# One graph network kernel on eight cores: the columns loaded with x, epsilon put on copies of the diagonal, the rows no longer spread by TensorE, and half of the adjacency split into rounded parts for two layers

## The chip, the cores and the metric

The kernel runs on the 8 cores of one Trainium2 chip. Each core works on one of eight graphs, and no core exchanges anything with another. The metric is the device time in microseconds (us) of the slowest core. The kernel before takes 175.82 us, the median of 3 runs (175.71 to 176.03).

## What is computed

For each graph there are 1024 nodes with 128 features (x) and a 1024x1024 matrix of weighted edges (adj). Four layers follow each other, each of this form:

```
h = relu(layernorm(x));  x = x + layer(h)
layer 0:  a = epsilon*h + adj @ h;  t = silu(rmsnorm(a @ W1 + b1) * rms_weight);  out = t @ W2 + b2
layer 1:  g = layernorm(h)*gamma + beta;  out = h + relu((adj @ g) @ W_rel + b_rel + g @ W_root)
layer 2:  out = adj @ (h @ weight) + bias
layer 3:  A = (adj != 0);  five GRU steps of h = gru(A^T @ (h @ weight_l), h);  out = h * mask
```

The hidden width of layer 0 is 512, all other widths are 128. Everything is float32. The kernel computes layer 2 as (adj @ h) @ weight.

## The kernel before

**Layout.** Nodes come in 8 tiles of 128. Nodes lie on partitions in `xb`, `ca` and `cb` (128 x 8 x 128), features lie on partitions in `ag_hi`, `h` and their like (128 x 1024). The transposed adjacency lies in `adj_raw` as 16 tiles of 128 x 512 float32: `adj_raw[:, c, m]` holds half c (0 or 1, 512 target nodes) of source tile m. A gather `adj @ h` is, for each half c, a sum over the 8 tiles m of one product of 128 x 128 by 128 x 512 in one bank of PSUM, `GATHER[c]`. In the order of steps `gather L c q` is layer L, half c, tiles 2q and 2q+1 (L446 to L461).

**Two kinds of product.** A product of plain float32 operands shows as two MATMUL records. In other places a float32 operand is split in two rounded parts (type float32r): the high part is a copy by ScalarE (ACT), the low part is the remainder, computed by VectorE (DVE) or GpSimd (POOL). The product is then three records: high by high, low by high, high by low (`product`, L403 to L411). The gathers of layers 0, 1 and 2 (L457) are of the first kind. The products with weights in layers 0 to 2 and the gates of the GRU (L407, L408, L411) are of the second kind. The GRU's gathers (L583) use an fp8 matrix `edges` of zeros and ones, made by DVE from `rows` (L936), with the state as two float16 parts.

**Order.** Each engine runs a list of steps written out by hand (`SP_ORDER`, `PE_ORDER`, `ACT_ORDER`, `DVE_ORDER`, `POOL_ORDER`), strictly in that order; semaphores join the engines. An engine that waits in one step holds all that stands behind it in its list.

**Loads.** The queue SP issues x in two halves, the 16 adjacency tiles (`cols c m`, 256 KB each, L374), the weights in four pieces (L395), `columns` (the bias columns and the mask, L385) and the 8 row tiles of adj (`rows t`, 512 KB, L381). There are 4 buffers for rows; `rows 4` to `rows 7` wait until `edge 0` to `edge 3` have been made. ACT issues three small loads: two lines (b1 and rms_weight; gamma, beta and the bias of layer 2) and epsilon, copied to 128 partitions.

**Start.** DVE clears `ca` and `h`, lines of which receive the two loads. TensorE warms up with 22 products of the identity (L421). It then spreads the lines over all partitions by multiplying with ones (`spread 0` to `spread 2`, L428 to L435, 512, 512 and 384 columns), and ACT copies the results out: `bias` (L813), `rmsrows` (L817), `affine` (L821). DVE makes `eps_ident` = epsilon times the identity (L859), after having waited for epsilon, and TensorE adds epsilon*h to the gather by 8 products of 128 columns (`eps c q`, L444).

**Layer 0.** For each node tile t: `b1 t` and `mlp1 t` (L469 to L480) into one of three banks; `square t` on ACT; `msq t` and `rms t` on POOL; `rms t` on DVE (L954), which frees the bank; `silu t` on ACT; `hidT t` turns the tile on TensorE and is split by ACT and DVE; `mlp2 v` takes two tiles; ACT adds b2 (L737), `mlpT v` turns back, and `x1 v` adds to x. From x1 the chain of layer 1's input runs for two tiles at a time: `stats`, `var`, `veps` (DVE), `norm 1` (ACT), `stats 2`, `centre`, `power` (POOL) and `affine` (DVE).

**Layers 1 to 3.** Layer 1 gathers, adds `root` and `conv`, turns (`convT`), adds x; the `fold` steps (L563) multiply GRU weights in advance. Layer 2's input comes by `scale 3` (DVE) and `relu3` (ACT). Layer 2 gathers, multiplies (`conv 2`, L543 to L545), adds x and `bl2` (POOL), and the GRU begins.

## Time and profile before

| what | value |
|---|---|
| median of 3 runs | 175.82 us |
| the profiled execution | 176.71 us |
| its span, slowest core (6) | 174.9 us |
| spans of the eight cores | 173.1 to 174.9 us |
| granted TensorE clock, mean of a core | 0.987 to 0.993 |
| TensorE busy | 164.3 us (94%) |
| DVE / ACT / POOL busy | 104.0 / 76.8 / 61.0 us |
| chain that ended last | PE 72%, DVE 7%, SP queue 6%, DMA 5% |

The span runs from the first to the last instruction of the slowest core; the profiled execution's own time holds the span and 1.8 us around it. Busy time of TensorE is not time at its peak: records overlap, and the end of a matmul is modelled. What a stream of matmuls costs is therefore read from the distance of their starts, or from the chain that ended last, which has the pieces end to end.

### The profile page before, as it was taken

What the parts mean: (1) busy time and instruction counts of PE and PEld (TensorE: products, weight loads), DVE (VectorE), ACT (ScalarE), POOL (GpSimd) and SP (SyncE); (2) the same over time, 40 slices, a digit from 0 to 9 for tenths busy, and PEclk for the clock granted to TensorE, in tenths of its full rate; (3) what the DMA queues carried; (4) which work ended last, traced back from release to release, by engine and by line L of the source; (5) the groups of instructions that cost most, each with busy time, mean ns of one, the idle gap of its engine ahead of it and who ended that gap; (6) DMA issues with size and microseconds to landing.
All of it is one profiled execution on the core that took longest, in us unless ns stands there. A gap on an engine that the chain in (4) does not pass through costs nothing.

```text
span 174.9 us, 2294 instructions; the slowest of 8 cores (173.1 to 174.9 us)
## 1 busy us (share of the span) xinstructions
PE 164.3 (94%) x732; PEld 105.7 (60%) x732; DVE 104.0 (59%) x279; ACT 76.8 (44%) x145; POOL 61.0 (35%) x87
## 2 busy tenths in 40 slices
PE   6999699998899999999999999999999999999941
PEld 6945274887744555446665765685578548665830
DVE  3702215689899678958771683376247635733694
ACT  2234337798536222310513851465156316531850
POOL 1404016234339012742344274036406612560220
PEclk9999999999999999999999999999999999999997
DMA  5779999700000340000000000000000000000003
GB/s 150 200 217 279 315 350 329 268 31 2 4 0 0 120 120 0 4 0 0 4 0 0 0 0 4 0 0 0 0 0 0 4 0 0 4 4 0 0 3 117
DMA packets 5056, 11.04 MB, mean 63 GB/s; under 512 B 818, under 2 KB 1203, under 8 KB 5044
## 3 DMA queue, kind: packets, MB, share of 16 engines
q1 hardware_dynamic: 4896, 10.89, 19.8%
q8 instruction: 6, 0.10, 0.2%
q10 hardware_dynamic: 148, 0.01, 0.1%
q14 instruction: 6, 0.05, 0.1%
HBM read 10.37 MB, written 0.52 MB: 62 GB/s over the span
## 4 chain that ended last, share of the span: by engine, by line
PE 72%; DVE 7%; SPq 6%; DMA 5%; ACT 3%; POOL 2%; issue 2%; DVEq 0%; ACTq 0%
PE bank L583 20%; PE bank L457 19%; PE bank L411 6%; PE bank L415 5%; DMA adj_raw<-in_adjT 5%; PE bank L407 5%; PE bank L408 5%; SPq L374 4%; DVE gru_work L1030 2%; POOL h_lo L1151 1%; DVE gru_work L1023 1%; PE bank L563 1%; DVE gru_work L1015 1%; SPq L395 1%; ACT gru_work L801 1%
## 5 line engine op out<-in xcount | busy, mean ns | idle before, releaser
L457 PE MATMUL bank<-adj_raw,cb 128*128 128x512 f32 x64 | 28.7, 596 | 1.5 <-DMA adj_raw<-in_adjT 1.3
L1100 POOL TENSOR_TENSOR rstd<-vareps,neghalf 128x2 f32<-128x2 f32 x20 | 14.5, 732 | 36.1 <-DVE vareps L896 18.8
L1134 POOL TENSOR_TENSOR gru_work<-gru_work,h 128x512 f32<-128x512 f32 x10 | 12.9, 1286 | 33.7 <-ACT gru_work L789 33.7
L457 PEld LDWEIGHTS bank<-adj_raw,cb 128*128 128x128 f32 x64 | 11.8, 190 | 15.3 <-issue 11.7
L583 PE MATMUL bank<-edges,gn_hi 128*128 128x512 fp8e4 x80 | 20.6, 380 | 0.2
L583 PE MATMUL bank<-edges,gn_lo 128*128 128x512 fp8e4 x80 | 20.5, 379 | 0.0
L1005 DVE SCALAR_TENSOR_TENSOR s_lo<-bank,s_hi 128x512 fp32r<-128x512 f32 x10 | 6.9, 692 | 18.6 <-ACT s_hi L769 18.6
L457 PE MATMUL bank<-adj_raw,h 128*128 128x512 f32 x32 | 14.7, 592 | 0.0
L769 ACT ACTIVATE s_hi<-bank 128x512 fp32r<-128x512 f32 x10 | 6.0, 598 | 17.6 <-PE bank L583 17.6
L407 PE MATMUL bank<-h_hi,w_hi 128*128 128x512 f32 x32 | 13.7, 427 | 0.0
L583 PEld LDWEIGHTS bank<-edges,gn_lo 128*128 128x128 f16 x80 | 7.8, 98 | 9.4
L411 PE MATMUL bank<-h_lo,w_hi 128*128 128x512 f32 x32 | 12.8, 399 | 0.4 <-POOL h_lo L1151 0.4
L1151 POOL TENSOR_TENSOR h_lo<-h,h_hi 128x512 fp32r<-128x512 f32 x10 | 12.8, 1280 | 0.8
L407 PE MATMUL bank<-s_hi,w_hi 128*128 128x512 f32 x30 | 12.8, 428 | 0.0
L583 PEld LDWEIGHTS bank<-edges,gn_hi 128*128 128x128 f16 x80 | 7.3, 98 | 9.2 <-issue 1.6
L1148 POOL TENSOR_SCALAR h_hi<-h 128x512 fp32r<-128x512 f32 x10 | 6.2, 621 | 18.3 <-DVE h L1038 12.3
L408 PE MATMUL bank<-h_hi,w_lo 128*128 128x512 f32 x32 | 12.5, 391 | 0.0
L703 ACT ACTIVATE ag_hi<-bank 128x512 fp32r<-128x512 f32 x6 | 3.6, 597 | 19.4 <-PE bank L457 19.4
L411 PE MATMUL bank<-s_lo,w_hi 128*128 128x512 f32 x30 | 11.8, 392 | 0.0
L408 PE MATMUL bank<-s_hi,w_lo 128*128 128x512 f32 x30 | 11.7, 390 | 0.0
L1030 DVE TENSOR_TENSOR gru_work<-gru_work 128x512 f32<-128x512 f32 (+1 forms) x11 | 8.0, 731 | 6.1 <-ACT gru_work L801 6.0
L941 DVE TENSOR_TENSOR ag_lo<-bank,ag_hi 128x512 fp32r<-128x512 f32 x6 | 4.2, 692 | 10.2 <-ACT ag_hi L703 10.0
(131 smaller groups left out, 329.4 us busy)
## 6 DMA issues: line engine op xcount, KB each, us to landing
adj_raw<-in_adjT SPq DMA_DIRECT2D x16, 256.0 KB, 9.4
rows<-in_adj SPq DMA_DIRECT2D x8, 512.0 KB, 10.6
gru_work<-in_weights SPq DMA_DIRECT2D x1, 704.0 KB, 14.3
xb<-in_x SPq DMA_DIRECT2D x2, 256.0 KB, 4.5
gru_work<-in_weights SPq DMA_DIRECT2D x2, 256.0 KB, 9.5
out<-xb SPq DMA_DIRECT2D x1, 256.0 KB, 2.0
out<-xb SPq DMA_DIRECT2D x2, 128.0 KB, 1.9
gru_work<-in_weights SPq DMA_DIRECT2D x1, 192.0 KB, 10.7
```

Source lines behind the costliest of these rows:

```text
L374: sp.dma_start(adj_raw[:, c, m, :], adjT[m * P:(m + 1) * P, half(c)]).then_inc(adj_in[c * KT + m], 16)
L407: pe.matmul(ps, wh, mh, start=start, stop=False)
L408: pe.matmul(ps, wl, mh, start=False, stop=False)
L411: return pe.matmul(ps, wh, ml, start=False, stop=stop)
L415: last = pe.transpose(ps[:, j * P:(j + 1) * P], source, ident[:, :])
L457: last = pe.matmul(GATHER[c][:, :], (cb, inner, cb)[layer][:, m, :], adj_raw[:, c, m, :], start=(m == 0), stop=(m == KT - 1))
L583: last = pe.matmul(P_S[c][:, :], piece[:, m, :], edges[:, m, half(c)], start=(a == 0 and m == 0 and piece is gn_hi), stop=(a == 1 and m == ...
L1005: dve.scalar_tensor_tensor(s_lo[:, half(c)], P_S[c][:, :], 1.0 / STATE_SCALE, s_hi[:, half(c)].bitcast(F32), ALU.mult, ALU.subtract).then_ ...
L1030: dve.tensor_tensor(rows_of, rows_of, r_t[:, c, within(q)], ALU.mult).then_inc(new_part_done, 1)
L1100: pool.tensor_tensor(rstd[j][:, ts], vareps[j][:, ts], neghalf[:, ts], ALU.pow).then_inc(rstd_done[j], 1)
L1134: pool.tensor_tensor(z_t[:, c, :], z_t[:, c, :], h[:, half(c)], ALU.mult).then_inc(old_part_done, 1)
L1151: pool.tensor_tensor(h_lo[:, half(c)], h[:, half(c)], h_hi[:, half(c)].bitcast(F32), ALU.subtract).then_inc(h_lo_done, 1)
```

## The change

`x_and_cols` holds the 20 bias columns and x in one buffer; the first load of x brings the columns and epsilon too, and the loads of columns and epsilon go. The spreading products, their three copies and the cleared lines go: rms_weight, and gamma, beta and the layer 2 bias, are loaded by `broadcast 0` and `broadcast 1`, each copied to 128 partitions by the DMA. b1 is loaded into two partitions by ACT.

In layer 0 the 128 columns on the diagonal are left out of the products of those tiles that hold them (`around_diagonal`). DVE makes a copy of each diagonal block with epsilon added (`eps m`), and `diag c` multiplies with those.

In layers 1 and 2 the gather of half c = 0 becomes three products of rounded parts for each tile. The adjacency's parts are made once: `adj m` on ACT (high) and on DVE (low). The parts of each layer's input are made anew: `input L p` on ACT (high) and on POOL (low), for two tiles at a time.

The orders of all engines are new; their start is shown, and the lists of layers 1 and 2 for TensorE and POOL.

```diff
 SP_ORDER = [
-    "x 0, cols 0 0, x 1, cols 0 1, cols 0 2, cols 0 3, cols 0 4, cols 0 5, weights 0, cols 0 6",
-    "cols 0 7, cols 1 0, weights 1, columns, cols 1 1, cols 1 2, cols 1 3, cols 1 4, rows 0, cols 1 5",
-    "cols 1 6, cols 1 7, weights 2, rows 1, rows 2, rows 3, weights 3, rows 4, rows 5, rows 6, rows 7",
-    "store 0, store 1 0, store 1 1",
+    "x 0, cols 0 0, x 1, cols 0 1, cols 0 2, cols 0 3, cols 0 4, cols 0 5, cols 0 6, weights 0",
+    "cols 0 7, cols 1 0, cols 1 1, cols 1 2, weights 1, cols 1 3, cols 1 4, broadcast 0, cols 1 5",
+    "cols 1 6, cols 1 7, rows 0, rows 1, rows 2, rows 3, rows 4, rows 5, rows 6, broadcast 1",
+    "weights 2, weights 3, rows 7, store 0, store 1 0, store 1 1",
 PE_ORDER = [
-    "warm 14, more 8, spread 0, spread 1, spread 2, gather 0 0 0, gather 0 0 1, eps 0 0, eps 0 1",
-    "gather 0 0 2, gather 0 0 3, gather 0 1 0, eps 1 0, b1 0, b1 1, eps 1 1, b1 2, mlp1 0, mlp1 1",
-    "mlp1 2, gather 0 1 1, gather 0 1 2, gather 0 1 3, b1 3, hidT 0, hidT 1, mlp1 3, b1 4, mlp1 4",
-    "b1 5, mlp1 5, mlp2 0, hidT 2, hidT 3, mlpT 0, b1 6, mlp1 6, b1 7, hidT 4, mlp1 7, hidT 5, mlp2 1",
-    "mlpT 1, mlp2 2, hidT 6, hidT 7, mlpT 2, mlp2 3, gather 1 0 0, mlpT 3, gather 1 1 0, fold 0",
-    "gather 1 0 1, yT 0, gather 1 1 1, gather 1 0 2, gather 1 0 3, yT 1, root 0, conv 1 0",
-    "gather 1 1 2, convT 0, gather 1 1 3, fold 1, root 1, conv 1 1, fold 2, convT 1, gather 2 1 0",
-    "gather 2 0 0, gather 2 0 1, gather 2 0 2, gather 2 0 3, gather 2 1 1, conv 2 0, gather 2 1 2",
-    "gather 2 1 3, fold 3, fold 4, h0T 0, conv 2 1, agg 0 0 0, agg 0 0 1, zh 0 0, rh 0 0, hn 0 0",
+    "warm 24, gather 0 0 0, gather 0 0 1, gather 0 0 2, diag 0, gather 0 0 3, b1 0, b1 1",
+    "gather 0 1 0, mlp1 0, mlp1 1, b1 2, mlp1 2, gather 0 1 1, b1 3, mlp1 3, gather 0 1 2, diag 1",
+    "gather 0 1 3, hidT 0, hidT 1, b1 4, b1 5, mlp1 4, mlp1 5, mlp2 0, hidT 2, hidT 3, mlpT 0, b1 6",
+    "mlp1 6, b1 7, mlp1 7, mlp2 1, hidT 4, hidT 5, mlpT 1, hidT 6, hidT 7, mlp2 2, mlp2 3, mlpT 2",
+    "mlpT 3, gather 1 1 0, gather 1 0 0, fold 0, yT 0, gather 1 1 1, gather 1 0 1, gather 1 1 2",
+    "gather 1 0 2, gather 1 0 3, root 0, yT 1, conv 1 0, gather 1 1 3, convT 0, root 1, fold 1",
+    "conv 1 1, convT 1, fold 2, fold 3, gather 2 1 0, gather 2 0 0, gather 2 0 1, gather 2 0 2",
+    "gather 2 0 3, gather 2 1 1, conv 2 0, gather 2 1 2, gather 2 1 3, fold 4, h0T 0, conv 2 1",
...
 ACT_ORDER = [
-    "lines, table 0, epsilon, norm 0 0, bias, norm 0 1, norm 0 2, weights 0, norm 0 3, gather 0 0",
+    "b1, table 0, bias, norm 0 0, norm 0 1, norm 0 2, adj 0, adj 1, adj 2, norm 0 3, weights 0",
+    "gather 0 0, adj 3, weights 1, adj 4, square 0, square 1, adj 5, square 2, silu 0, silu 1",
+    "square 3, silu 2, silu 3, gather 0 1, hidT 0, hidT 1, square 4, square 5, mlp2 0, hidT 2, silu 4",
...
 DVE_ORDER = [
-    "setup, stats 0 0, var 0 0, veps 0 0, stats 0 1, var 0 1, veps 0 1, stats 0 2, share, stats 0 3",
-    "var 0 2, var 0 3, eps, veps 0 2, bias, veps 0 3, gather 0 0, weights, edge 0, rms 0, rms 1",
-    "rms 2, edge 1, gather 0 1, hidT 0, hidT 1, rms 3, rms 4, rms 5, x1 0, hidT 2, stats 1 0, hidT 3",
+    "setup, stats 0 0, var 0 0, veps 0 0, stats 0 1, var 0 1, veps 0 1, stats 0 2, var 0 2, veps 0 2",
+    "share, eps 0, stats 0 3, eps 1, eps 2, eps 3, var 0 3, veps 0 3, bias, weights, adj 0",
+    "gather 0 0, adj 1, adj 2, adj 3, adj 4, rms 0, rms 1, eps 4, eps 5, eps 6, eps 7, adj 5, rms 2",
+    "rms 3, edge 0, edge 1, gather 0 1, hidT 0, hidT 1, edge 2, edge 3, rms 4, rms 5, x1 0, hidT 2",
...
 POOL_ORDER = [
...
+    "power 2 0, input 1 0, power 2 1, input 1 1, power 2 2, power 1 1, power 1 2, power 2 3",
+    "input 1 2, input 1 3, weights 2, weights 3, power 1 3, power 3 0, power 3 1, input 2 0",
+    "power 3 2, input 2 1, power 3 3, input 2 2, input 2 3, bl2 0, bl2 1, bl2 2, bl2 3, power 4 0",
...
+            def gather_diagonal(c):
+                pe.wait_ge(diagonal_done, (c + 1) * TC)
+                pe.wait_ge(normed[0], (c + 1) * TC)
+                for j in range(TC):
+                    m = c * TC + j
+                    pe.matmul(GATHER[c][:, j * P:(j + 1) * P], cb[:, m, :], diagonal[:, m, :],
+                              start=False, stop=False)
+            def around_diagonal(c, m):
+                j = m % TC
+                pieces = [slice(0, j * P), slice((j + 1) * P, CH)]
+                for piece in pieces:
+                    if piece.start < piece.stop:
+                        last = pe.matmul(GATHER[c][:, piece], cb[:, m, :], adj_raw[:, c, m, piece],
+                                         start=(m == 0), stop=(m == KT - 1))
+                return last
             def gather(layer, c, q):
...
+                if layer and c == 0:
+                    k = layer % 2
+                    pe.wait_ge(fn_hi_done[layer], q + 1)
+                    if layer == 1:
+                        pe.wait_ge(adj_hi_done, 2 * q + 2)
+                    for m in part_tiles(q):
+                        pe.matmul(GATHER[c][:, :], fn_hi[:, k, m, :], adjT_hi[:, m, :],
+                                  start=(m == 0), stop=False)
+                    pe.wait_ge(fn_lo_done[layer], q + 1)
+                    for m in part_tiles(q):
+                        pe.matmul(GATHER[c][:, :], fn_lo[:, k, m, :], adjT_hi[:, m, :],
+                                  start=False, stop=False)
+                    if layer == 1:
+                        pe.wait_ge(adj_lo_done, 2 * q + 2)
+                    for m in part_tiles(q):
+                        last = pe.matmul(GATHER[c][:, :], fn_hi[:, k, m, :], adjT_lo[:, m, :],
+                                         start=False, stop=(m == KT - 1))
...
+            def adj_hi(m):
+                act.wait_ge(adj_in[m], 16)
+                act.activation(adjT_hi[:, m, :], adj_raw[:, 0, m, :], ACT.Copy).then_inc(adj_hi_done, 1)
+            def input_hi(layer, p):
...
+                act.activation(fn_hi[:, layer % 2, part(p), :], src[:, part(p), :], ACT.Copy
+                               ).then_inc(fn_hi_done[layer], 1)
...
+            def add_epsilon(m):
+                c, j = divmod(m, TC)
+                dve.wait_ge(adj_in[c * KT + m], 16)
...
+                dve.scalar_tensor_tensor(diagonal[:, m, :], ident[:, :], col(EPSC),
+                                         adj_raw[:, c, m, j * P:(j + 1) * P], ALU.mult, ALU.add
+                                         ).then_inc(diagonal_done, 1)
...
+            def adj_lo(m):
+                dve.wait_ge(adj_hi_done, m + 1)
+                dve.tensor_tensor(adjT_lo[:, m, :], adj_raw[:, 0, m, :], adjT_hi[:, m, :].bitcast(F32),
+                                  ALU.subtract).then_inc(adj_lo_done, 1)
...
+            def input_lo(layer, p):
+                pool.wait_ge(fn_hi_done[layer], p + 1)
+                pool.tensor_tensor(fn_lo[:, layer % 2, part(p), :], (None, inner, cb)[layer][:, part(p), :],
+                                   fn_hi[:, layer % 2, part(p), :].bitcast(F32), ALU.subtract
+                                   ).then_inc(fn_lo_done[layer], 1)
```

Beside that: `norm 0` on ACT now releases each tile by itself, `share` is 1.0 where it was 2/128 (b1 now lies in two partitions instead of being spread), and the GRU's steps keep their work but not all of their places in the lists.

## Rows read from the trace of the kernel before

The columns of the first group are: from:to in us, length, then for PE, PEld (weight load), DVE, ACT and POOL the busy us and the number of instructions, the granted clock of TensorE (1.00 is the full 2.4 GHz), the busy share of the DMA engines, and GB/s.

**Rows 1.** The stretches of the run: busy time of each engine, TensorE clock, DMA.

```profile
0.00:10.40 10.40, 8.88 (x49) 7.84 (x50) 4.60 (x26) 3.30 (x7) 2.45 (x10) 1.00 0.63 171
10.40:31.20 20.80, 19.35 (x63) 10.36 (x62) 6.29 (x13) 8.88 (x21) 5.34 (x11) 1.00 0.98 312
31.20:47.40 16.20, 14.98 (x107) 13.31 (x106) 13.51 (x39) 13.26 (x31) 6.01 (x13) 1.00 0.19 68
47.40:68.40 21.00, 20.87 (x71) 11.19 (x70) 17.26 (x72) 8.11 (x16) 6.56 (x9) 1.00 0.17 50
68.40:86.40 18.00, 18.00 (x66) 9.66 (x65) 14.23 (x44) 4.92 (x11) 7.87 (x14) 1.00 0.00 1
86.40:172.00 85.60, 82.18 (x386) 53.30 (x384) 47.45 (x86) 38.31 (x61) 32.80 (x32) 1.00 0.01 4
```

**Rows 2.** Chain that ended last, 68 to 90 us: start, length, what.

```profile
68.40 10.30 PE bank L457 x24
```

**Rows 3.** Timeline of TensorE, 97 us: start, length, what, count.

```profile
97.21 0.39 PE L407 MATMUL bank<-s_hi,w_hi 128*128 128x512 f32 x1
...
97.90 0.39 PE L407 MATMUL bank<-h_hi,w_hi 128*128 128x512 f32 x1
```

**Rows 4.** Groups by line: the epsilon products (busy us, mean ns, idle before).

```profile
L444 PE MATMUL bank<-gn_lo,cb 128*128 128x128 f32 x16 | 2.3, 274 | 0.0
```

**Rows 5.** Timeline, first 31 us: waits for data and what arrived when.

```profile
8.30 0.30 PEld L428 LDWEIGHTS bank<-ca,ones_f 128*128 128x128 f32 x2
...
12.96 0.29 DVE L859 TENSOR_SCALAR gn_lo<-ident,cols 128x128 f32<-128x128 f32 x1 [4.91 <-DMA cols<-in_epsilon]
...
13.25 0.30 PEld L457 LDWEIGHTS bank<-adj_raw,cb 128*128 128x128 f32 x2 [0.57 <-DMA adj_raw<-in_adjT]
...
19.15 0.60 ACT L703 ACTIVATE ag_hi<-bank 128x512 fp32r<-128x512 f32 x1 [2.50 <-PE bank L457]
...
21.28 1.12 PE L457 MATMUL bank<-adj_raw,cb 128*128 128x512 f32 x2 [1.31 <-DMA adj_raw<-in_adjT]
...
30.47 0.69 DVE L936 TENSOR_SCALAR edges<-rows 128x1024 fp8e4<-128x1024 f32 x1 [1.45 <-DMA rows<-in_adj]
```

**Rows 6.** DMA issues, 17.64 to 17.88 us: the last adjacency tile, us to landing.

```profile
adj_raw<-in_adjT SPq DMA_DIRECT2D x1, 256.0 KB, 10.5
```

**Rows 7.** Timeline of TensorE, 32 us: the first product after the first layer's gather.

```profile
32.05 0.47 PE L477 MATMUL bank<-w_hi,ag_hi 128*128 128x512 f32 x1
```

**Rows 8.** Groups by line: casts, remainders and other work like the added.

```profile
L1120 POOL TENSOR_TENSOR w_lo<-gru_work,w_hi 128x384 fp32r<-128x384 f32 (+1 forms) x3 | 3.3, 1092 | 0.0
...
L826 ACT ACTIVATE w_hi<-gru_work 128x512 fp32r<-128x512 f32 (+1 forms) x4 | 2.3, 566 | 0.1
...
L699 ACT ACTIVATE cb<-cb 128x256 f32<-128x256 f32 x4 | 1.7, 414 | 3.7 <-DVE cb L912 3.7
...
L1061 DVE TENSOR_TENSOR w_lo<-gru_work,w_hi 128x512 fp32r<-128x512 f32 x1 | 0.7, 681 | 0.0
```

**Rows 9.** Timeline, 99 to 104 us: one DVE form beside GpSimd and alone.

```profile
99.94 0.69 DVE L1030 TENSOR_TENSOR gru_work<-gru_work 128x512 f32<-128x512 f32 x1 [0.79 <-ACT gru_work L801]
...
103.40 1.28 POOL L1134 TENSOR_TENSOR gru_work<-gru_work,h 128x512 f32<-128x512 f32 x1
...
103.98 1.25 DVE L1030 TENSOR_TENSOR gru_work<-gru_work 128x512 f32<-128x512 f32 x1
```

**Rows 10.** Timeline, 66.5 to 68.5 us: the end of the second layer's convolution.

```profile
66.57 0.40 PE L411 MATMUL bank<-ag_lo,w_hi 128*128 128x512 f32 x1
...
66.81 0.81 PE L563 MATMUL bank<-gru_work 128*128 128x384 f32 x2
67.00 0.69 ACT L750 ACTIVATE hid<-bank,cols 128x512 f32<-128x512 f32 x1 [1.43 <-PE bank L411]
...
67.75 0.66 PE L415 MATMUL bank<-ident,hid 128*128 128x128 f32 x4
```

**Rows 11.** Waits of the DMA queue SP: us in total, times, longest.

```profile
SPq L381 <- DVE edges L936: 39.1, 4, 25.1
```

More of the change, by code:

```diff
@@ L369, in load_x @@
             def load_x(c):
[L370 to L371 removed]
+                own = slice(C + CH, C + N) if c else slice(0, C + CH)
+                sp.dma_start(x_and_cols[:, own], x[:, own]).then_inc(x_in[c], 16)
             def load_cols(c, m):
@@ L382, in load_rows, with load_rows_of @@
                              ).then_inc(rows_in[t % ROWS], 16)
-            def load_columns():
-                sp.dma_start(cols[:, 0:16], t_in["columns"]).then_inc(columns_in, 16)
+            def load_rows_of(k):
+                dst, start, done = ((rms_b, 0, rms_in), (affine_b, H, affine_in))[k]
+                sp.dma_start(dst[:, :], t_in["lines"][start:start + (H, 3 * D)[k]].partition_broadcast(P)
+                             ).then_inc(done, 16)
             def store(c, q=None):
@@ L397, in _ @@
             run(SP_ORDER, {"x": load_x, "cols": load_cols, "rows": load_rows,
-                           "store": store, "columns": load_columns,
+                           "store": store, "broadcast": load_rows_of,
                            "weights": load_weights})
@@ L659, in _ @@
             run(PE_ORDER, {
-                "warm": keep_warm, "more": keep_warm, "spread": spread, "eps": eps_h, "gather": gather, "b1": mlp1_bias, "mlp1": mlp1,
+                "warm": keep_warm, "diag": gather_diagonal, "gather": gather, "b1": mlp1_bias, "mlp1": mlp1,
                 "hidT": hid_turn, "mlp2": mlp2, "mlpT": mlp_turn, "yT": y_turn, "root": root,
@@ L834, in _ @@
             run(ACT_ORDER, {
-                "epsilon": epsilon, "lines": load_lines, "table": table,                 "norm": norm_apply, "relu3": input_relu, "gather": agg_hi, "square": square,
+                "b1": load_b1, "table": table,                 "norm": norm_apply, "relu3": input_relu,
+                "input": input_hi, "adj": adj_hi, "gather": agg_hi, "square": square,
                 "silu": silu, "hidT": hidT_hi, "mlp2": mlp_bias, "yT": y_hi_piece, "relu": conv_relu,
```

166 lines of the change are left out of this document (72 added, 94 removed), and 77 rows, old and new, of tables (ACT_ORDER, DVE_ORDER, PE_ORDER, POOL_ORDER).

## The prediction

> **What bounds the kernel now.** I read the table of stretches first [rows 1]. From 47.4 us to 172 us TensorE is busy in 121.05 of 124.6 us at the full clock, and the longest pieces of the chain are its gathers: the chain shows 24 records of L457 end to end in 10.30 us [rows 2]. In these stretches a microsecond of products removed is a microsecond won, if what feeds TensorE keeps up. Before that it is otherwise. From 10.4 to 31.2 us the DMA engines are busy at 0.98 (312 GB/s), and TensorE waits for adjacency tiles at 13.25 and at 21.28 [rows 5]. From 31.2 to 47.4 no engine is full (TensorE 14.98, DVE 13.51, ACT 13.26 of 16.2): a chain from engine to engine for each node tile, whose start is set by the end of layer 0's gather.
>
> **Layers 1 and 2: split products.** 24 records in 10.30 us are 12 plain products: 0.858 us each [rows 2]. Three rounded products start at 97.21 and the next one at 97.90, so a rounded triple takes 0.69 us [rows 3]. Gain for a tile 0.17 us; 8 tiles in each of two layers give 16 x 0.17 = **2.7 us**. Both stand inside the full stretches.
>
> What pays for it lies on other engines. ACT: 8 copies like L826 (0.57 each, mean of two sizes) and 8 of 256 columns like L699 (0.41) make 7.8 us. DVE: 8 remainders like L1061 (0.68) make 5.4. POOL: 8 remainders of 256 columns; the only near row, L1120, mixes sizes (1.09 for 384 and 512 columns), by columns some 0.7, in all 5.6 [rows 8]. Six of the eight adjacency splits stand before 31.2 us, where ACT and DVE are busy 8.88 and 6.29 of 20.8 us; the other two take in layer 1 the place of two edges (0.75 each) that move forward. They cost nothing while those engines have room; gone, the cover would cost up to 0.69 for each late adj_lo. In layer 1 a part of the input comes to TensorE about 0.41 + 0.7 + 0.1 = 1.2 us later than before. TensorE is given `gather 1 1 q`, which needs no split, ahead of `gather 1 0 q` (1.72 us of work), and first multiplies two high parts (0.46), so 1.2 is covered. What is late next is `affine 3` with `input 1 3`: I place them some 0.2 us before their use.
>
> **Rows 9 speak against it.** DVE's L1030 takes 0.69 us by itself and 1.25 beside a POOL remainder-like operation (103.40 to 104.68); both read two operands from SBUF [rows 9]. So each of the 8 POOL remainders may hold a DVE operation by up to 0.56 us. Half of them fall in layer 1, where DVE has 17.26 busy of 21.0 us and its chain feeds TensorE: 4 x 0.56 = 2.2 us at worst. The bound below is nothing. I take nothing in the sum, as the delay has to meet a two-operand DVE step each time and the slack of a 1.72 us gather stands behind each, and make it a rival.
> The Trainium skill, "SBUF — State Buffer", section "Who interferes with whom", states it as a lock: a DVE instruction with two SBUF inputs and a GpSimd instruction that reads SBUF exclude each other for the whole instruction. By that rule the sum would lose up to the 2.2 us; the trace agrees in kind (1.25 against 0.69).
>
> **Layer 0's gather.** Removed are the spreading (the gather starts at 10.4, after a warm-up ending at 8.30), 16 records for epsilon in 2.3 us, and DVE's wait until 12.96 for epsilon, behind which the normalization of tiles 4 to 7 stood [rows 4, 5]. The diagonal blocks cost as much as they save in the big products (128 of 512 columns each, a quarter of 0.858 us). Added are 2 warm-up products, about 0.3 us.
> An earlier start gains little by itself, since data set the pace: tile `cols 0 3` is there at 13.25 in both kernels, as the bytes ahead of it are the same. Behind it stand its own three quarters (0.64), two full tiles (1.72), the diagonal (512 columns in four blocks, 0.86 by columns; the 2.3 us of 16 such records bound it at 1.15) and two full tiles (1.72): 18.2 us, where the old kernel's high copy starts at 19.15 [rows 5]. The second half follows the data: `cols 1 1` moves up by 0.26 MB, at 312 GB/s 0.85 us, from 21.2 to about 20. Before it ends TensorE does `mlp1 0` to `mlp1 3` instead of `mlp1 0` to `mlp1 2`, 0.92 more. The last tile landed at about 17.5 + 10.5 = 28.0 [rows 6]. Ahead of it `rows 0` (0.52 MB) and weights 2 (0.2 MB, which was behind it, so nothing) change places with `broadcast 0` (0.26 MB): 0.26 MB less, 0.8 us: 27.2. `diag 1` needs all four blocks of DVE, 27.6; then 0.86 for the diagonal and 1.3 for two tiles of three quarters: **29.8**, 1.4 us before the old end at 31.2. The old `mlp1 3` starts only at 32.05 [rows 7]; the new one is done by 29.8.
>
> But `gather 0 1` on DVE (the low part) is queued behind `edge 0` and `edge 1`. The second edge waited for its rows until 30.47 [rows 5], and the bytes ahead are the same within 0.07 MB. So the low part ends at about 32.0, not at 30.6, against 32.55 before. `mlp1 4` can start its high products ahead of it. In the old kernel `mlp1 5` ended at 34.8, in the new one by this working at 33.0: 1.8 us earlier, with one node tile fewer left. From there ACT, DVE and TensorE do the same work in about the same order. The gather of layer 1 starts once `mlpT 3` has been turned, in the old order it started before; that wait is 0.5 us, and 0.22 of `mlpT 3` moves ahead of it and is not lost. The full stretch starts at 45.9 instead of 47.4, with that 0.2 already done. I take **1.7 us**, ends 0.5 (the low part's 0.55 alone) and 2.6 (one node tile's 0.92 more, if TensorE is what holds the chain).
>
> **Other edits.** `broadcast 1` stands behind `rows 6`, which waits for `edge 2`: SP's waits for edges are 39.1 us in 4, so it matters what stands behind them [rows 11]. `edge 2` comes at about 34, so 0.2 MB of affine rows, and weights 2 and 3 behind them, land before 42; `centre 0` wants the first at 44, the products want the others after 50: nothing, with 2 us of margin. The loss is in `convT 1`: in the old order `fold 2` (0.65) filled the 0.69 us of ACT's relu after `conv 1 1`; TensorE idled 0.3 [rows 10]. Now nothing lies between: **0.65 us lost**. `fold 3`, moved ahead, is work moved and not added. In the GRU the same instructions run, with 82.18 of 85.6 us busy already, and the end is bound by the last chain: nothing, ends plus and minus 1 us (about a third of the 3.4 idle).
>
> **Sum.** 2.7 + 1.7 - 0.65 = 3.75. The profiled execution (176.71, a span of 174.9 and 1.8 around it) would come to 172.95. It lies 0.89 above the median of the runs, and I predict against the median: 175.82 - 3.75 = 172.07, rounded to **172.1 us**.
>
> **Rivals.**
> A. *The start gives nothing lasting*: the stretch to 47.4 is a chain and may be bound elsewhere (POOL's powers, late rows). For: no engine is full there, and DVE's list waits twice for DMA. Against: one tile fewer is left. Then 2.7 - 0.65 + 0.0 to 0.5: about 173.5.
> B. *POOL and DVE hold each other*: 2.2 us of the 3.75 goes: 174.3. For: rows 9. Against: slack of 1.72 a gather.
> C. *More*: the gates' stalls also shrink by 1 us, and the start is worth its upper end: 170.3. For: 3.4 us idle in the GRU. Against: half of it is the closing chain.
> D. *Slower: `broadcast 0` is a slow transfer*. 128 copies are read from one row of 2 KB; it stands ahead of `cols 1 5` to `cols 1 7`, and `eps 7`, `diag 1` and the end of the gather wait for these one for one. I counted 0.8 us for it; from 4.6 us on it turns the gain into a loss. At an eighth of 312 GB/s it takes 6.7, 5.9 more: 178.0. For: no transfer of this kind is in the trace but epsilon's half kilobyte, which took until 12.96. Against: the tiles issued around that one took just as long.
> E. *It doesn't do what it says*: no gain in the rounded products since new weights are loaded for each. Against: rows 3 have new weights for each product too. 174.8.
>
> **Chances.** Forecast 0.58 (own range 171.2 to 173.2), A 0.14, B 0.09, C 0.08, D 0.07, E and no change 0.04. A measurement of this kernel can tell about 0.2% (0.35 us). Faster 0.88, same 0.04, slower 0.08. The range that leaves out no more than D, the far half of B and part of C: 170.6 to 174.2.
>
> **What would show it.** In the new profile: in the chain, 24 records of rounded gathers end to end in about 5.5 us, twice, at a granted clock of 1.00; the end of layer 0's gather near 29.8 and its high copy after it; the first gather of layer 1 near 45.8; TensorE idle 0.9 us before `convT 1`; the GRU's first gather near 82.7 instead of 86.4; no wait of TensorE for POOL's input remainders above 0.3 us. A wait for `adj_raw` past 28 us would show D, DVE operations of 1.2 us beside POOL's remainders B. A GRU stretch that differs by over 1 us from 85.6, or a first layer 1 gather after 47, would make the prediction wrong.

## The result: 1.6% slower, not 2% faster

The changed kernel takes **178.64 us**, the median of 4 runs (178.09 to 180.03). The kernel before took 175.93 beside it (175.71 to 176.49, 4 runs). The ratio is 1.0161, with a 95% interval of 1.0097 to 1.0225. The forecast was 172.1 with a range to 174.2, so it missed by 6.5 us and in sign.

The profiled execution took 178.09 us, with a span of 176.3 on its slowest core (5). Its table of stretches, cut at the same steps as [rows 1] (layer 0's products, the start of layer 1's gather, of layer 2's gather, of the GRU's first gather), has these lines. The columns are those of [rows 1].

```profile
10.40:45.30 34.90, 31.39 (x172) 23.69 (x171) 25.92 (x64) 23.30 (x53) 10.72 (x21) 1.00 0.87 253
45.30:66.04 20.74, 19.96 (x78) 12.76 (x77) 19.33 (x76) 10.76 (x23) 11.16 (x15) 1.00 0.00 0
66.04:86.65 20.61, 18.41 (x71) 11.70 (x70) 13.29 (x42) 6.06 (x14) 11.59 (x17) 0.92 0.01 2
86.65:172.30 85.65, 81.81 (x382) 52.72 (x381) 46.86 (x83) 38.38 (x61) 32.97 (x32) 1.00 0.01 4
```

The start is as forecast (45.3 us where 45.8 was worked out) and layer 1 too (20.74). Layer 2 is not: it was to take 18.14 - 1.37 - 0.65 = 16.12 us, and takes **20.6**. TensorE is busy in 18.41 of these, and its granted clock is 0.92. The GRU takes 0.9 us more than it did: from its first gather to the end of VectorE's last new state 85.98 us, and 85.08 before.

**Where layer 2 lost it.** The timeline of core 5 shows first VectorE, then GpSimd, then TensorE (start, length, what, count, and in brackets the idle time ahead and what ended it):

```profile
69.42 0.60 DVE L943 TENSOR_SCALAR cb<-x_and_cols,meanvar,rstd 128x128 f32<-128x128 f32 x2 [0.34 <-POOL rstd L1136]
69.94 2.49 DVE L967 TENSOR_SCALAR edges<-rows 128x1024 fp8e4<-128x1024 f32 x4
72.35 1.02 DVE L1104 TENSOR_TENSOR w_lo<-bank,w_hi 128x384 fp32r<-128x384 f32 x2
...
70.06 3.65 POOL L1145 TENSOR_TENSOR fn_lo<-cb,fn_hi 128x256 fp32r<-128x256 f32 x2 [0.67 <-ACT fn_hi L731]
...
73.07 0.74 PE L464 MATMUL bank<-adjT_hi,fn_lo 128*128 128x512 f32 x2 [1.94 <-POOL fn_lo L1145]
...
74.62 1.06 PE L464 MATMUL bank<-adjT_hi,fn_lo 128*128 128x512 f32 x2
75.47 1.06 PE L469 MATMUL bank<-adjT_lo,fn_hi 128*128 128x512 f32 x2
```

VectorE makes `edge 4` to `edge 7` in a row from 69.94 to 72.43. GpSimd's last two remainders of layer 2's input start at 70.06, just behind. Together they take 3.65 us, and the first ends only at 73.03, 0.6 us after the last edge. TensorE waits 1.94 us for it. The chain that ended last has the same piece, and the two pairs behind it at half speed:

```profile
70.06 2.97 POOL fn_lo L1145
73.07 0.74 PE bank L464 x2
...
74.83 0.85 PE bank L464 x2
75.68 0.85 PE bank L469 x2
```

A pair of products takes 0.85 us there. On core 2, after the same wait, the starts of such pairs lie 0.46 apart:

```profile
73.19 0.72 PE L464 MATMUL bank<-adjT_hi,fn_lo 128*128 128x512 f32 x2 [1.94 <-POOL fn_lo L1145]
...
74.68 0.62 PE L464 MATMUL bank<-adjT_hi,fn_lo 128*128 128x512 f32 x2
75.14 0.62 PE L469 MATMUL bank<-adjT_lo,fn_hi 128*128 128x512 f32 x2
```

The table of stretches over 69.0 to 76.5 us names the reason. These are the lines of core 1 and of core 2; the granted clock is the number after the last bracket:

```profile
69.00:76.50 7.50, 5.56 (x18) 4.11 (x17) 3.71 (x8) 1.93 (x5) 6.96 (x10) 0.77 0.00 1
...
69.00:76.50 7.50, 5.56 (x23) 3.91 (x23) 4.20 (x10) 3.03 (x7) 6.83 (x10) 1.00 0.00 1
```

On cores 1, 4, 5 and 6 the clock fell to its lower level (1.2 GHz) for a while after the wait, and layer 2 took 20.56 to 20.61 us. On the other four it stayed at 2.4 GHz and layer 2 took 18.98 to 19.01. The slowest core is one of the first four (span 176.3; the longest of the other four has 174.8), so the metric pays 1.5 of these 1.6 us.

**Reading the runs below.** In most later executions some pairs of cores, of either kernel, ran at a lower clock, which moves the slowest core by some us, so the times in the table (changed kernel or variant, and in brackets the kernel before beside it) are medians of the executions least touched by it. Two other quantities see less of it. One is the length of each stage, read in the profile from TensorE's first product of one stage to the next; on cores at full clock it agrees within 0.05 us for layers 1 and 2 and 0.2 us for the GRU. The other is the median span over all cores of all executions. In the first comparison (edges late, fill, z first, plain) it is 176.3 for the kernel before, not the 173.8 to 174.0 of the other three, so there I don't use it.

| kernel | layer 1 | layer 2 | GRU | median core span | time (before) |
|---|---|---|---|---|---|
| before | 20.86 | 18.14 | 85.1 | 173.8 to 174.0 | 175.93 |
| changed | 20.67 | 18.99 / 20.6 | 86.0 | 175.4 | 178.64 (175.93) |
| edges late | 20.66 | 17.4 | 86.0 | 173.4 | 176.95 (178.35) |
| fill | 20.66 | 18.77 / 19.0 | 86.0 / 87.5 | 175.8 | 180.71 (178.35) |
| z first | 20.67 | 18.98 / 20.56 | 85.4 | 175.3 | 178.64 (178.35) |
| plain | 22.02 | 18.13 | 86.0 | 175.6 | 178.58 (178.35) |
| folds back | 20.09 | 17.96 | 85.4 | 172.9 | 176.31 (178.37) |
| before, 1-z first | 20.85 | 18.14 | 85.7 | 174.5 | 177.09 (178.37) |
| two edges | 20.68 | 17.78 | 86.0 | 174.0 | 177.63 (178.37) |
| edges late, z first | 20.67 | 17.38 | 85.4 | 172.8 | 175.84 (178.37) |
| edges in gaps | 20.67 | 17.03 | 85.4 | 172.6 | 175.90 (178.75) |
| gaps, folds, variance | 20.25 | 17.63 | 85.4 | 173.0 | 176.28 (178.75) |
| broadcast early | 20.67 | 18.98 / 20.56 | 86.0 | 177.6 | 181.92 (178.75) |
| gaps, fold 3 back | 20.09 | 17.61 | 85.4 | 172.3 | 175.35 (175.93) |

The GRU runs here from its first gather to the end of VectorE's last new state. (The expectations below count to TensorE's last transposes, which the changed kernel closes in one piece and the kernel before in two, so that the two kernels' numbers can't be set beside each other: 85.7 and 85.14.) Where two numbers stand, the second is that of the cores whose clock fell in layer 2 or just behind it.

### The profile page after: what moved, and what is told of

The parts are those of the page before. It is cut to its first block, busy times and chain, and to the rows that moved or that the text cites. A ratio compares the mean times of both kernels' runs of the same rounds, so it can differ in the third digit from the quotient of the medians.

```text
span 176.3 us, 2381 instructions; the slowest of 8 cores (172.3 to 176.3 us)
## 1 busy us (share of the span) xinstructions
PE 161.2 (91%) x754; PEld 109.9 (62%) x754; DVE 111.6 (63%) x292; ACT 83.6 (47%) x159; POOL 69.9 (40%) x95
## 4 chain that ended last, share of the span: by engine, by line
PE 61%; DVE 8%; DMA 7%; issue 6%; POOL 5%; SPq 5%; ACT 4%; POOLq 1%; DVEq 0%; ACTq 0%
PE bank L608 19%; DMA rms_b<-in_lines 7%; PE bank L483 7%; PE bank L420 5%; PE bank L424 5%; PE bank L416 5%; PE bank L417 5%; SPq L381 4%; PE bank L464 2%; PE bank L469 2%; POOL fn_lo L1145 2%; POOL h_lo L1193 1%; PE bank L447 1%; PE bank L460 1%; DVE gru_work L1066 1%
## 5 line engine op out<-in xcount | busy, mean ns | idle before, releaser
L1136 POOL TENSOR_TENSOR rstd<-vareps,neghalf 128x2 f32<-128x2 f32 x20 | 14.7, 742 | 23.1 <-DVE vareps L927 12.7
L608 PE MATMUL bank<-edges,gn_hi 128*128 128x512 fp8e4 x80 | 20.6, 380 | 0.1
L483 PE MATMUL bank<-adj_raw,cb 128*128 128x512 f32 x32 | 16.0, 622 | 0.7 <-DMA adj_raw<-in_adjT 0.7
L1190 POOL TENSOR_SCALAR h_hi<-h 128x512 fp32r<-128x512 f32 x10 | 6.7, 667 | 18.7 <-DVE h L1074 13.0
L1066 DVE TENSOR_TENSOR gru_work<-gru_work 128x512 f32<-128x512 f32 (+1 forms) x11 | 8.9, 819 | 6.5 <-ACT gru_work L838 6.5
L740 ACT ACTIVATE ag_hi<-bank 128x512 fp32r<-128x512 f32 x6 | 3.6, 598 | 16.2 <-PE bank L483 9.5
L844 ACT ACTIVATE gn_hi<-bank 128x512 f16<-128x512 f32 x8 | 4.8, 594 | 12.2 <-PE bank L424 12.2
L483 PEld LDWEIGHTS bank<-adj_raw,cb 128*128 128x128 f32 x32 | 6.3, 204 | 6.7 <-issue 5.9
L424 PE MATMUL bank<-ident,h 128*128 128x128 f32 x48 | 7.5, 277 | 3.2 <-DVE h L1074 3.2
```

What stands on the lines that cost most here:

```text
L424: last = pe.transpose(ps[:, j * P:(j + 1) * P], source, ident[:, :])
L483: last = pe.matmul(GATHER[c][:, :], (cb, inner, cb)[layer][:, m, :], adj_raw[:, c, m, :], start=(m == 0), stop=(m == KT - 1))
L608: last = pe.matmul(P_S[c][:, :], piece[:, m, :], edges[:, m, half(c)], start=(a == 0 and m == 0 and piece is gn_hi), stop=(a == 1 and m == ...
L1066: dve.tensor_tensor(rows_of, rows_of, r_t[:, c, within(q)], ALU.mult).then_inc(new_part_done, 1)
L1136: pool.tensor_tensor(rstd[j][:, ts], vareps[j][:, ts], neghalf[:, ts], ALU.pow).then_inc(rstd_done[j], 1)
```

## The experiments

### 1. Do the edge tiles hold GpSimd?

The changed kernel, VectorE's list:

```diff
-    "veps 3 3, scale 3 2, scale 3 3, edge 4, edge 5, edge 6, edge 7, fold 1, fold 2, gather 2 0",
+    "veps 3 3, scale 3 2, scale 3 3, fold 1, fold 2, gather 2 0, edge 4, edge 5, edge 6, edge 7",
```

> Only DVE's list changes: edge 4 to edge 7 move behind the low part of layer 2's first gather half, to where DVE waits anyway. Theory P (four edge operations in a row on DVE keep GpSimd's remainder of layer 2's input from running, TensorE idles about 2 us for it, and its clock then falls to half for some 3 us): the two remainders take about 0.75 us each instead of 3.65 together, the granted clock between 66 and 80 us is 1.00 on all cores, the GRU's first gather starts 3 to 4 us earlier than in the changed kernel (near 83 instead of 86.8), and the time falls from 178.6 by about 3.5 to 175. Rival Q (the split input is late by its own length: a copy on ACT and a remainder on POOL behind each relu, whatever the edges do): less than 1 us is won and TensorE still waits for the remainder by more than 1 us.

GpSimd's two remainders by themselves (core 1), and what TensorE still waited for:

```profile
69.48 0.74 POOL L1145 TENSOR_TENSOR fn_lo<-cb,fn_hi 128x256 fp32r<-128x256 f32 x1 [0.68 <-ACT fn_hi L731]
70.42 0.74 POOL L1145 TENSOR_TENSOR fn_lo<-cb,fn_hi 128x256 fp32r<-128x256 f32 x1 [0.20 <-ACT fn_hi L731]
...
74.13 2.70 DVE L967 TENSOR_SCALAR edges<-rows 128x1024 fp8e4<-128x1024 f32 x4
...
80.77 0.66 PE L424 MATMUL bank<-ident,ca 128*128 128x128 f32 x4 [0.76 <-DVE ca L943]
```

0.74 in place of 2.97, no wait for a remainder, and no core lost its clock in layer 2: 17.4 us on all eight. The same four edge tiles only moved in one list. The new wait of 0.76 is for `scale 4`, which now stands behind them. The time came to 176.95 us and not to the expected 175. Five cores of the profiled execution have spans of 172.0 to 173.4, but cores 5 and 7 (174.7 and 174.9) lost their clock in layer 0, of which experiment 5 has the cause, and core 0 (174.8) began layer 1 late, at 46.9.

Half of the edge tiles then show how the price grows. **Two edges** puts them where the kernel before had them:

```diff
-    "veps 3 3, scale 3 2, scale 3 3, edge 4, edge 5, edge 6, edge 7, fold 1, fold 2, gather 2 0",
+    "veps 3 3, scale 3 2, scale 3 3, edge 4, edge 5, fold 1, fold 2, gather 2 0, edge 6, edge 7",
```

> The changed kernel with VectorE's edge tiles where the kernel before had them: 4 and 5 ahead of fold 1, 6 and 7 behind the remainder of layer 2's first half. If an edge tile holds GpSimd's remainder for as long as it runs: the first late remainder takes about 1.5 us in place of 2.97, TensorE's wait for it falls from 1.94 to some 0.5 us, no core falls to half clock, and layer 2 takes 17.4 to 17.7 on all cores. If the hold is paid once whatever the number of edge tiles: the wait stays near 1.9 and four cores fall to half clock again.

```profile
70.28 2.45 POOL L1145 TENSOR_TENSOR fn_lo<-cb,fn_hi 128x256 fp32r<-128x256 f32 x2 [0.67 <-ACT fn_hi L731]
...
70.16 1.29 DVE L967 TENSOR_SCALAR edges<-rows 128x1024 fp8e4<-128x1024 f32 x2
...
72.09 0.73 PE L464 MATMUL bank<-adjT_hi,fn_lo 128*128 128x512 f32 x2 [0.73 <-POOL fn_lo L1145]
```

(Core 1.) The pair of remainders takes 2.45, that is 1.48 and 0.97 more; with four edge tiles it was 3.65, 2.17 more. The edge tiles reach 1.17 and 2.37 us past the start of the first remainder. So GpSimd stands still nearly as long as VectorE goes on, and it is not paid once. TensorE waits 0.73, somewhat more than the 0.5 expected, no core drops in layer 2, which takes 17.78, slightly over the expected 17.4 to 17.7.

The Trainium skill, "SBUF — State Buffer", section "Who interferes with whom", lists `tensor_scalar` among the operations that can take the ports shared with GpSimd, the other one then being blocked and not slowed. The trace agrees in the effect (2.97 us in place of 0.74): the edge tiles are that operation, with one operand from SBUF. That they take those ports here is inferred from the effect.

### 2. Idle time and clock

**Fill** leaves the edge tiles, and gives TensorE a plain gather between the rounded ones:

```diff
-gather 2 1 0, gather 2 0 0, gather 2 0 1, gather 2 0 2, gather 2 0 3, gather 2 1 1, conv 2 0, gather 2 1 2
+gather 2 1 0, gather 2 0 0, gather 2 0 1, gather 2 1 1, gather 2 0 2, gather 2 0 3, gather 2 1 2, conv 2 0
```

> Only TensorE's list changes: gather 2 1 1 (1.72 us of plain products, whose input is there) moves ahead of gather 2 0 2, and gather 2 1 2 ahead of conv 2 0. Theory P: the remainders still take 3.65 us together, but TensorE's idle time before them falls from 1.9 to about 0.2 us and its clock stays at 1.00 through layer 2; the time falls by 3 to 3.5 us to about 175.3. If only the idle time counted and not the clock, it would be 1.7. Rival Q expects the same here as P.

On core 3, what TensorE waited for in layer 2:

```profile
72.26 0.73 PE L464 MATMUL bank<-adjT_hi,fn_lo 128*128 128x512 f32 x2 [0.23 <-POOL fn_lo L1145]
...
81.93 0.66 PE L424 MATMUL bank<-ident,ca 128*128 128x128 f32 x4 [1.66 <-DVE ca L943]
```

The wait for the remainder came out as expected, the time didn't (180.71 us, 175.3 expected): layer 2 takes 18.74 to 18.79 on six cores. `conv 2 0` starts later, and the chain from it over VectorE's sum and GpSimd's power to `h0T` makes TensorE wait 1.66 us instead. On five of the six the GRU behind that wait shows no loss (85.96 to 86.12 us). On the other two cores, 1 and 7, the clock fell behind the new wait, here on core 7:

```profile
82.64 0.66 PE L424 MATMUL bank<-ident,ca 128*128 128x128 f32 x4 [1.66 <-DVE ca L943]
...
84.88 1.93 PE L608 MATMUL bank<-edges,gn_hi 128*128 128x512 fp8e4 x4
...
83.00:89.00 6.00, 5.97 (x28) 3.25 (x27) 5.00 (x20) 0.84 (x2) 3.80 (x4) 0.72 0.00 0
```

The four products of the GRU's first gather take 1.93 us there (1.04 at full clock), layer 2 takes 18.93 and 19.00, and core 7's GRU 87.46. So the fall of the clock moved with the wait: behind the 1.94 us in layer 2 it is gone, and behind 1.66 us at `h0T` it appears. What decides between the cores is not shown.

**Plain** takes the rounded parts away: all gathers of layers 1 and 2 are plain float32, and the `adj` and `input` steps are out of all lists (`if layer and c == 0:` becomes `if False:`).

> The gathers of layers 1 and 2 are plain float32 products again and the splits of the adjacency and of the inputs are gone from all lists; the rest of the change stays. Theory P: the start of layer 1 stays near 45.5 us, layer 1 costs 1.4 us more on TensorE, layer 2 has no wait for GpSimd and a clock of 1.00, and ends 1.4 + 1.4 later than a split without stall would: GRU start near 85, total about 177. So the split as placed loses 1.6 us where it should win 2.7. Rival R (the loss is in the start or the GRU and the split wins after all): over 178.6.

There is no wait for a remainder, but layer 1 takes 22.02: the split is worth 1.35 us there, as priced (1.37). Layer 2 takes 18.13, where 18.14 - 0.65 = 17.49 follows from `fold 3` having moved out. The missing 0.64 lies at `h0T`, whose weight load waits 0.56 for VectorE's sum, and in 0.26 of waiting for a remainder of VectorE behind it, partly at the same time as other work. `fold 3` had covered that wait. Layers 1 and 2 take 40.16 together: 1.16 more than the kernel before (39.00), 1.1 less than the changed kernel's cores whose clock fell and 0.5 more than its other cores. The total of about 177, 1.6 below the changed kernel, was missed: 178.58 (177.82 and 179.34), beside 178.64 for the changed kernel.

### 3. The GRU

ScalarE's last half step. **z first** is the changed kernel with the old order; **before, 1-z first** is the kernel before with the new one:

```diff
 z first
-    r 4 1, 1-z 4 1, z 4 1, n 4 1 0, n 4 1 1
+    r 4 1, z 4 1, n 4 1 0, 1-z 4 1, n 4 1 1
 before, 1-z first
-    r 4 1, z 4 1, n 4 1 0, 1-z 4 1, n 4 1 1
+    r 4 1, 1-z 4 1, z 4 1, n 4 1 0, n 4 1 1
```

> Only the end of ACT's list changes: in the last half step sigmoid z stands ahead of 1-z again, as in the kernel before. Theory Z (z 0.6 to 0.7 us late makes GpSimd's last z*h late, and with it DVE's product beside it and the last state): the time from TensorE's last gate product to the end of the span falls by 0.7 us, the total by as much, to about 177.9. Rival: the end is set by tanh and DVE alone, nothing changes (178.6).

> The kernel before, with one thing of the change alone: in ScalarE's last half step 1-z is made ahead of z, as the changed kernel does. If that order is the 0.6 us that the GRU lost: from the first gather to the last transposes 85.7 us in place of 85.14, and the time 0.3 to 0.4% longer. If the loss came from something else in the GRU's new orders: 85.1, no difference.

The changed kernel (core 5), ScalarE, GpSimd and TensorE at the end:

```profile
168.73 0.69 ACT L832 ACTIVATE gru_work<-bank,x_and_cols 128x512 f32<-128x512 f32 x1 [1.30 <-PE bank L420]
169.31 0.68 ACT L826 ACTIVATE gru_work<-bank,x_and_cols 128x512 f32<-128x512 f32 x1
...
170.07 1.27 POOL L1176 TENSOR_TENSOR gru_work<-gru_work,h 128x512 f32<-128x512 f32 x1 [4.05 <-ACT gru_work L826]
...
172.34 0.77 PE L424 MATMUL bank<-ident,h 128*128 128x128 f32 x4 [3.22 <-DVE h L1074]
```

With z first (core 3), GpSimd has waited 0.58 us less for ScalarE when z*h starts, and TensorE's last wait is 0.58 shorter:

```profile
167.30 1.27 POOL L1176 TENSOR_TENSOR gru_work<-gru_work,h 128x512 f32<-128x512 f32 x1 [3.47 <-ACT gru_work L826]
...
169.58 0.77 PE L424 MATMUL bank<-ident,h 128*128 128x128 f32 x4 [2.64 <-DVE h L1074]
```

The swap alone in the kernel before does the opposite: GpSimd waits 4.05 us on all eight cores, where it waited 3.47, the GRU takes 85.65 to 85.71 us on all eight cores where it took 85.07 to 85.10, and the median core span rises from 173.95 to 174.5. So 0.58 us is settled in both directions. The ratio to the kernel before, 0.992 (0.989 to 0.995), says nothing on it: it compares slowest cores, and the expected 0.3 to 0.4% is less than what the clock of single pairs makes there.

The swap is not the whole: with z first 85.4 us remain, 0.3 over the kernel before. By the timeline the new orders start z*h of the last step's first half 78.05 us after the GRU's first gather, and the old ones 77.52, 0.5 later; the closing steps then give 0.2 back. Which list does it was not tried.

### 4. What is the split worth with both faults mended?

**Edges late, z first** joins the edits of 1 and 3. **Folds back** has those too, and `fold 2` and `fold 3` again where the kernel before had them:

```diff
-conv 1 1, convT 1, fold 2, fold 3, gather 2 1 0, ... gather 2 1 3, fold 4, h0T 0
+conv 1 1, fold 2, convT 1, gather 2 1 0, ... gather 2 1 3, fold 3, fold 4, h0T 0
```

> The changed kernel with only the two faults mended: edge tiles 4 to 7 late, z ahead of 1-z; the folds stay where the change put them. The losses should add: layer 1 20.67, layer 2 17.4, the GRU 85.1, 3.2 + 0.6 us under the changed kernel's slowest core, about 174.5 us, 0.99 of the time before. That the folds' place is worth 1.3 us by itself would show against the run with the folds back.

> The changed kernel with three of its orders put right: edge tiles 4 to 7 behind the remainder of layer 2's first half, z ahead of 1-z in the last half step, and fold 2 again ahead of convT 1 and fold 3 again ahead of fold 4, as the kernel before had them. My theory (the split is worth what it was priced at, the rest was lost by orders): layer 1 about 19.4 us (20.67 less 0.65 for fold 3 and 0.65 of idle time that fold 2 covers), layer 2 about 17.4 (fold 3 fills the 0.81 that TensorE waited for VectorE's sum in the run with late edge tiles), the GRU 85.1. Together about 5 us below the changed kernel's slowest core: some 173 us, 0.98 to 0.985 of the time before. Rival (DVE and GpSimd hold each other wherever the extra passes lie, so nothing is to be had): not under 175.9.

Against the kernel before beside them the ratios are 0.987 (0.981 to 0.994) and 0.9875 (0.985 to 0.990); by median core spans 1.15 and 1.05 us are won. So both beat it, but the expected difference between the two did not show. Layers 1 and 2 take 38.05 together in both. Folds back does not idle at `convT 1`, but here (core 3):

```profile
64.50 1.96 PE L483 MATMUL bank<-adj_raw,cb 128*128 128x512 f32 x4 [0.55 <-ACT cb L736]
```

TensorE now arrives before the relu of layer 2's input. **Edges in gaps** gives VectorE's edge tiles the places where it waited itself:

```diff
-    "... scale 3 3, fold 1, fold 2, gather 2 0, edge 4, edge 5, edge 6, edge 7, conv 2 0",
+    "... scale 3 3, fold 1, fold 2, edge 4, edge 5, edge 6, gather 2 0, edge 7, conv 2 0",
```

> The changed kernel with z ahead of 1-z, and VectorE's edge tiles in gaps of its own that the last run shows: 4, 5 and 6 behind fold 2, when GpSimd's last remainder has ended, and 7 behind the remainder of layer 2's first half, where VectorE waited 1.2 to 1.9 us for TensorE. If the 0.81 us that TensorE still waited for VectorE's sum (and the 0.3 us in which its pipeline filled again behind it) came from the four late edge tiles: layer 2 takes 16.2 to 16.5 us in place of 17.4, what the split alone was priced to leave, with no wait for remainders, and the time is 174.5 to 175 beside some 175.8 for the run with late edge tiles on the same chip. Rival (the scaling chain of layer 2 is as long as that by itself): still 17.4.

Layer 2 takes 17.03, not 16.2 to 16.5. TensorE's wait of 0.81 is gone, but its weight load at `h0T` still waits 0.55 for VectorE's sum and a product behind it 0.27. On core 0 GpSimd pays too, at a harmless place, for eight additions that took 3.35 us alone:

```profile
71.57 5.16 POOL L1170 TENSOR_TENSOR x_and_cols<-x_and_cols,affine_b 128x128 f32<-128x128 f32 x8
...
71.68 2.63 DVE L967 TENSOR_SCALAR edges<-rows 128x1024 fp8e4<-128x1024 f32 x3
```

The last two kernels try to remove what remains. The first also has both folds back and `var 3 0, veps 3 0` ahead of `gather 1 1` on VectorE; the second puts `fold 3` alone back.

> The last kernel with fold 2 ahead of convT 1 and fold 3 ahead of fold 4, and with the variance of layer 1's first part, and its epsilon, ahead of the remainder of the gather on VectorE. Folds back alone gained nothing: layer 1 took 20.09 and layer 2 17.96, 38.05 together as with the folds moved (38.06), since TensorE then waited 0.55 us for ScalarE's relu of the first input. If that wait is the chain over the variance: layer 1 takes 19.5 to 19.7, layer 2 16.8 to 17.0, together 36.4 to 36.6, some 0.5 us below the kernel with the edge tiles in gaps alone. If the chain hangs on something else: 0.55 us of waiting stays, together 36.9 to 37.1.

> The kernel with edge tiles in gaps and z first, and fold 3 alone put back to where the kernel before had it, between layer 2's gather and h0T; fold 2 stays behind convT 1. With the edge tiles in gaps layers 1 and 2 took 20.67 + 17.03 = 37.70 us, and with both folds back and the variance early 20.25 + 17.63 = 37.88. My account: some 0.64 us of what the split won is given back at h0T, because fold 3 no longer covers the wait for VectorE's sum (the run with plain products and no fold 3 there took 18.13 where 17.49 was worked out). Then layer 1 takes 20.0, layer 2 17.0 to 17.3 with fold 3 in it, together 37.0 to 37.3. If instead layer 2's input chain (relu, copy, remainder) is what the freed 0.65 us runs into, as with both folds back: 37.6 to 37.9, no gain, and weight loads wait for fn_hi and fn_lo.

Layers 1 and 2 took 37.88 and 37.71 us, beside 37.70 with the folds moved: the rival of the last expectation was right. Its weight loads (core 3) wait where the input is made:

```profile
67.69 0.30 PEld L460 LDWEIGHTS bank<-adjT_hi,fn_hi 128*128 128x128 f32 x2 [0.28 <-ACT fn_hi L731]
68.50 0.30 PEld L464 LDWEIGHTS bank<-adjT_hi,fn_lo 128*128 128x128 f32 x2 [0.52 <-POOL fn_lo L1145]
```

Whatever covers one wait uncovers another. Of the 39.00 us of the kernel before, the products would allow 39.00 - 2.74 = 36.3; 37.7 is what the orders tried reach. So 1.3 us of the 2.7 remain, and about 1.4 go to the chains across the engines. Against the kernel before the three with gaps stand at 0.986 (0.979 to 0.993), 0.987 (0.978 to 0.996) and, where the kernel before took 175.93 beside it, **0.9955 (0.9926 to 0.9983)**. The last is the best known: 175.35 us median of 12, with a median core span 1.5 us below the kernel before. The other two ratios look better because the kernel before took 178.75 beside them; by core spans the three lie between 1.0 and 1.5 us below it.

### 5. The start

> The changed kernel with the broadcast of the RMS weights issued four places earlier on SP's queue, ahead of adjacency tile 1 1. It took 11.2 to 13.0 us from issue to landing and TensorE waited 0.85 to 1.25 us behind it on VectorE's hid. If it sets the start: the first gather of layer 1 at a mean of 44.2 to 44.5 over the cores in place of 45.4 (mean of the 64 cores run so far with the change's start; the kernel before: 45.96 over 16). If its 256 KB only take the place of the adjacency tiles: those land later, TensorE waits for them, and the mean stays at 45 to 46.

```diff
-    "cols 0 7, cols 1 0, cols 1 1, cols 1 2, weights 1, cols 1 3, cols 1 4, broadcast 0, cols 1 5",
+    "cols 0 7, cols 1 0, broadcast 0, cols 1 1, cols 1 2, weights 1, cols 1 3, cols 1 4, cols 1 5",
```

In the changed kernel the broadcast shows in the chain and ahead of VectorE's first use (core 5), and it took 13.0 us from issue to landing; adjacency tiles took 9.1:

```profile
10.84 12.98 DMA rms_b<-in_lines
23.92 0.76 DVE hid L990
```

TensorE then waits 1.25 us for `hid`. The other profiles say more than this one. Over the 88 cores of the eleven profiles with the broadcast at this place, that wait has a mean of 1.3 us and reaches 2.68, and on 9 cores (none of the profile above) the clock fell behind it. These are VectorE and TensorE of core 4 of two edges, and the stretches 25 to 30 us of its cores 3 and 4, whose waits are 2.67 and 2.68:

```profile
24.25 1.41 DVE L990 SCALAR_TENSOR_TENSOR hid<-bank,rrms,rms_b 128x512 f32<-128x512 f32 x2 [3.30 <-DMA rms_b<-in_lines]
...
25.06 0.50 PE L495 MATMUL bank<-bias_mix,share 128*128 128x512 f32 x1 [2.68 <-DVE hid L990]
...
25.00:30.00 5.00, 4.08 (x23) 3.53 (x24) 4.83 (x10) 2.87 (x6) 0.84 (x2) 1.00 0.83 332
...
25.00:30.00 5.00, 4.94 (x19) 3.90 (x20) 4.53 (x11) 3.21 (x6) 0.74 (x2) 0.66 0.87 332
```

On the 9 cores layer 1 began at a mean of 47.2 us, on the other 79 at 45.2. On none of the 16 cores profiled with the old start did the clock fall there. In the profiled executions of edges late, of edges late with z first, and of gaps, folds, variance such a core is the slowest (174.9, 174.0 and 174.6 us).

Issued earlier it took 12.7 us, and TensorE waited for the adjacency instead (core 0):

```profile
21.48 1.10 PE L483 MATMUL bank<-adj_raw,cb 128*128 128x512 f32 x2 [3.64 <-DMA adj_raw<-in_adjT]
```

Core 0 kept its clock behind this wait. The other seven waited 2.0 to 3.3 us and lost theirs; from 19 to 28 us their granted clock is 0.62 or 0.81. Layer 1 began at a mean of 48.3 us (47.0 on core 0), nearly 3 us later, and the time was 181.92, 1.020 (1.010 to 1.029) of the kernel before. The first theory fell at this place of the queue; what the start would gain if the weights came early without delaying adjacency tiles was not tried. Tiles issued behind the broadcast are held by it for more than its 256 KB at 312 GB/s (0.8 us).

## Why the prediction was wrong, step by step

- **Split products, 2.7 us: right as a price.** Layer 1 shows 1.35 us (plain 22.02, split 20.67). The eight tiles of layer 2 take 5.5 us where nothing holds them.
- **"They cost nothing while those engines have room": this step failed.** I named the two `edge` steps that move forward only as room for adjacency remainders, and looked for the clash of VectorE and GpSimd in layer 1 alone, at steps with two operands from SBUF, as in [rows 9]. It came in layer 2, where four `edge` steps of one operand, moved together in front of the last two remainders, held GpSimd for 2.2 us. Rival B had this mechanism, but not this place, and its price left out the clock. TensorE's wait of 1.94 and then 1.6 us at half clock are 3.5 of the 4.5 us that layer 2 took over 16.1. I had the order lists in front of me: `scale 3 3` and the last relu, then `edge 4` to `edge 7` on one engine and `input 2 2, input 2 3` on another at the same time.
- **`fold 3` "is work moved and not added": incomplete.** It covered a wait at `h0T` (0.64 us, from the plain run). With it 4.2 of the 4.5 are accounted for; the last 0.3 have no row of their own.
- **`convT 1`, +0.65: right.** Its idle time is 0.78 us. The later runs show that it could not simply be had back, since layer 2's input was not ready either.
- **The start, -1.7: mechanism right, size too large.** Layer 0's gather ended at 29.4 (forecast 29.8), layer 1's began at 45.3 on the profiled core (45.8). But I compared with the slowest core of one execution, 47.4 [rows 1], and the seven others of that execution began at 45.0 to 46.1. Over 16 cores with the old start the mean is 45.96, over the first 64 with the new one 45.39: **0.6 us**. Which core is slowest differs from run to run, and the term should have been taken from the middle of the eight. The term also left out that `rms 0` waits for the broadcast (experiment 5): TensorE waits 1.3 us for it in the mean, and layer 1 begins 2 us later where the clock falls. How much of the missing 1.1 us this is was not isolated.
- **The GRU, "nothing, ends plus and minus 1": mis-sized at the far end.** It is 0.9 us: 0.58 from one swap in the step that closes the kernel, where nothing covers it, and 0.3 from the other orders. I counted instructions and not their order.
- **Rival D** (slow broadcast) was right that the transfer is slow (9.2 to 13.7 us on the eight cores) and wrong on the effect: what is late is not an adjacency tile but VectorE's first `hid`. In the profiled execution that costs TensorE at most 1.25 us, which alone would not turn the sign; in the other profiles up to 2.68 us, and on 9 of 88 cores the clock.

By stages, against my own forecast on the profiled core: start -0.46, layer 1 -0.09, layer 2 +4.49, which puts the first gather of the GRU at 86.65 and not 82.7; then the GRU +0.9. These 4.8 us are not yet the 6.5. About 0.2 more lie behind the last new state. The median is 0.55 above the profiled execution. And the sum took gains read on one slowest core (176.71) off a median (175.82), which is 0.89.

**What stays open.** Why the clock fell on four cores and stayed on four others after the same wait (1.93 to 1.95 us on all eight) isn't settled. The set differs from run to run: cores 1, 4, 5 and 6 here, 1, 2, 5 and 7 with the early broadcast, two cores with z first. In layer 0 and in fill it is the same: of two waits of 2.67 and 2.68 us one cost the clock, waits of 1.66 us did on two cores of eight, and the longest wait of all (3.64, core 0 of the early broadcast) did not. In the kernels whose wait for a remainder was below 0.8 us, layer 2 is equal on all eight cores within 0.05 us, except in fill, whose two longer cores are those that lost the clock behind the other wait. The 0.3 us of the GRU's other orders are open too, and so is a way to order layers 1 and 2 below 37.7 us.
